# The last layer of a two-layer decoder as one block: time mix, memory read and feed forward interleaved batch by batch

## The chip, the cores and the metric

The kernel runs on one core of one Trainium2 chip. The metric is the device time of one launch in microseconds; of several runs the median is taken. The engines are named as the profile names them: PE (matmul, with PEld for its weight loads), DVE (vector), ACT (scalar, activation functions), POOL (GpSimd) and SP, which issues the transfers here. Each engine works through its own instructions strictly in the written order, and semaphores order the engines among each other.

## The reference, cut to what matters

The input is `x` of 4 batches by 256 tokens by 256 features, with 512 context tokens for each batch. Layer 0 (retention, attention over the context, mixture of experts) is not changed, apart from the last instructions of the mixture. Layer 1, which the change concerns, is:

```
xx  = concat(x[:, 1:2], x[:, :-1]) - x                       # neighbour difference along the tokens
k   = (x + xx * time_mix_k) @ Wk.T ; r = (x + xx * time_mix_r) @ Wr.T      # 352 wide
state_t = state_{t-1} * exp(-exp(time_decay)) + relu(k_t)    # a scan over 256 tokens of a batch
out = layernorm((state * r) @ Wv.T) * gamma + beta
x   = layernorm(x + out)
p   = softmax(where(mask, (x @ memory.T) / 16, -1e30)) ; x = layernorm(x + p @ memory)
g, u = e4m3(x) @ e4m3(w_gating[0]), e4m3(x) @ e4m3(w_gating[1])            # 1024 wide, bf16 out
x   = layernorm(x + e4m3(gelu(g) * u) @ e4m3(w_linear))
```

## The kernel before

The 1024 tokens lie in `X` as 8 tiles of 128 tokens (two tiles are a batch). `build` (L97) runs a chain of stages, each of which is a block of its own: all engines meet at its end. The stages that matter here are the last four.

- `mixture` (L1516) works on half of the tokens at a time. At its end `last_down` (L1695) writes the last expert's products into PSUM places that nothing else uses any more, DVE adds them in `combine` (L1857, L1872), and layer normalisation of tiles 4 to 7 (`SECOND`, L1933 to L1936) follows, in which POOL makes the reciprocal root (`Norm.rsqrt`, L1492) between DVE's statistics (L1485, L1489) and DVE's application (L1511). Meanwhile PE and ACT turn the time mix's weights (L1714, L1763, L1808 to L1811).
- `time_mix` (L1939) handles all tokens at once: PE turns them (L2008), ACT copies them out of PSUM (L2052), DVE makes the difference (L2077, L2078) and the two mixes (L2069), PE projects in blocks of 512 columns (L2019), ACT applies relu (L2056), DVE scans 1024 columns (L2095) and multiplies by r (L2099), PE makes the output (L2031), and DVE normalises twice. POOL adds the bias to the residual for all tiles in one instruction (L1993). PE also turns the memory tokens (L2041).
- `memory_read` (L2129) takes the tokens tile by tile: scores (L2193), mask, maximum and bias (L2259 to L2262), exponentials on ACT (L2240), turned probabilities (L2202, L2250), product with the memory (L2211), and the addition (L2266 to L2268).
- `feed_forward` (L2285) takes one chunk of 128 hidden features at a time for all 1024 tokens: gate and up products (L2369), ACT's three passes (L2391, L2395, L2397), and five DVE instructions (L2412 to L2420) that multiply gate and up and round the product to e4m3 precision: a power of two is cut out of the number's own exponent, scaled by `E4M3_BIG`, added in float32 (`af`) and subtracted again. Then PE multiplies by the last weights (L2379), for 256 tokens at a time.

In each of the last three stages PE begins only when the stage before has normalised its last tile, and DVE does the last normalisation with PE and ACT idle.

Of the kernel before, what the change touches and what calls it, by code (L numbers as in the profile page):

```python
# [30 lines left out]
E4M3_BIG, E4M3_LEAST = 1.5 * 2.0 ** 20, 2.0 ** -6  # L31

# [64 lines left out]
def build(nc, d, out):  # L97
    with ExitStack() as whole:
# [27 lines left out]
        with ExitStack() as middle:  # L126
# [1321 lines left out]
def time_mix_weights(d, sb, sem):  # L1448
# [5 lines left out]
    for m, name in enumerate(("L1_attn_Wk", "L1_attn_Wr")):  # L1454
# [3 lines left out]
                wvT=sb("mix_wvT", [P, len(HC), E]))  # L1458
# [57 lines left out]
def mixture(nc, d, g, moe, mix, mem, ffn):  # L1516
# [10 lines left out]
    with ctx:  # L1527
# [64 lines left out]
        s_xn = sem("last_tokens_normed")  # L1592
        s_mwp = sem("mix_weights_in_psum")
# [7 lines left out]
        SECOND = [range(t, t + 2) for t in range(CT, NT, 2)]  # L1601
# [9 lines left out]
        def _(pool):  # L1611
# [13 lines left out]
            for tiles in FIRST + SECOND:  # L1625
                norm.rsqrt(pool, tiles)

        @block.tensor
        def _(pe):
# [65 lines left out]
            def last_down(it):  # L1695
# [71 lines left out]
        def _(act):  # L1767
# [20 lines left out]
            for it in range(NI):  # L1788
                h_in(it, 0)
                for n in range(NE):  # L1790
# [23 lines left out]
        def _(dve):  # L1814
# [42 lines left out]
            def combine(it, n):  # L1857
# [3 lines left out]
                for t in range(CT):  # L1861
# [9 lines left out]
                    else:  # L1871
                        ins = nc.vector.tensor_tensor(out=x, in0=o, in1=x, op=ALU.add)  # L1872
                    ins.then_inc(s_c, 1)

# [18 lines left out]
            def final_norm(tiles):  # L1893
                norm.apply(dve, tiles, lambda t: X[:, t, :], lambda t: xt[:, t, :])
# [44 lines left out]
def time_mix(nc, d, g, mix, mem):  # L1939

    ctx = ExitStack()
    with ctx:
        def sb(name, shape, dt=F32):
            return ctx.enter_context(nc.sbuf_tensor("mix_" + name, shape, dt))

        def pb(name, shape, dt=F32):
            return ctx.enter_context(nc.psum_tensor("mix_" + name, shape, dt))

        def sem(name):
            return ctx.enter_context(nc.semaphore("mix_" + name))  # L1950

        X, ident, rows, bcol = g["X"], g["ident"], g["rows"], g["bcol"]
        NH = len(HC)
        wT, wvT = mix["wT"], mix["wvT"]
        dec = sb("dec", [P, NH])
        keep = sb("keep", [P, T])
        A = sb("A", [P, NH, T])
        xT = sb("xT", [P, EC, T])
        dx = sb("dx", [P, EC, T])
        xm = sb("xm", [P, 2, EC, T])  # L1960
        kk = sb("kk", [P, NH, T])
        st = sb("st", [P, NH, T])
        y = sb("y", [P, NT, E])
        xb = sb("xb", [P, NT, E])
        pV = pb("pV", [P, 2, 512])
        pX = pb("pX", [P, 2, 512])
        pK = pb("pK", [P, 2, 512])
        pR = pb("pR", [P, 2, 512])
        s_mTp = sem("memory_turned_in_psum")
        s_mT = sem("memory_turned")  # L1970
        s_dec = sem("decay_ready")
        s_keep = sem("keep_mask_ready")
        s_xTp = sem("xT_in_psum")
        s_xT = sem("xT_ready")
        s_xm = sem("mixed_ready")
        s_kp = sem("k_in_psum")
        s_kk = sem("k_relu_ready")
        s_rp = sem("r_in_psum")
        s_so = sem("output_ready")
        s_vp = sem("v_in_psum")  # L1980
        s_xb = sem("residual_ready")
        s_dve = sem("dve_chain")
        inner, norm = Norm(nc, g, lambda name: sem("inner_" + name)), Norm(nc, g, sem)
        block = ctx.enter_context(nc.Block())
        TB = T // 512
# [465 lines left out]
```

## Time and profile before

| what | us |
|---|---|
| median of 3 runs (907.66 to 908.76) | 908.57 |
| the profiled execution's own time | 912.64 |
| its span, first to last instruction | 910.9 |
| mean granted clock of PE over the span, as a share of 2.4 GHz | 0.868 |
| busy over the span: PE, DVE, ACT, POOL | 701.0, 726.8, 463.1, 321.7 |

The profile is one execution, and its own time is 1.7 us above its span and 4.1 us above the median of the runs. A difference worked out inside the span is therefore taken off the median. Times within the span are counted from its start. Granted clock 0.50 means 1.2 GHz, 1.00 means 2.4 GHz.

### The profile page before, as it was taken

The numbers are of one execution on the slowest core, as the hardware profiler recorded it, in microseconds if no ns is written. First come the engines' busy times: TensorE is split into PE (matmuls) and PEld (weight loads), VectorE is DVE, ScalarE is ACT, GpSimd is POOL, SyncE is SP. The second block draws the span as 40 slices with busy tenths as digits, with TensorE's granted clock in tenths as the row PEclk, the third lists the DMA queues.
The fourth block names the chain that finished last, engine by engine and source line by source line (L and its number), as shares of the span: only waits on it lengthen the run. The fifth ranks groups of instructions, "written<-read, shape, count | busy, mean of one in ns | idle before, by whom it ended". The sixth has DMA issues, their size and how long they took to land. (4 is left out here: it accounts for less than half of the span.)

```text
span 910.9 us, 14656 instructions
## 1 busy us (share of the span) xinstructions
PE 701.0 (77%) x4937; PEld 415.0 (46%) x4979; DVE 726.8 (80%) x1565; ACT 463.1 (51%) x536; POOL 321.7 (35%) x232
## 2 busy tenths in 40 slices
PE   5999998674767666667766768999999978759653
PEld 4677766452233333233323336556555543636312
DVE  1868678866999999899989994878576978737396
ACT  5143140453888888788878883323132321113471
POOL 4002213220777877677767763000000130200002
PEclk9999897977787878778788789999799988969786
DMA  6200001200555656455555557300000000000001
GB/s 195 83 25 1 0 1 53 63 1 13 106 110 104 108 103 108 95 99 109 101 97 102 108 103 204 111 1 0 1 0 1 1 0 1 0 1 0 1 0 47
DMA packets 153561, 51.40 MB, mean 56 GB/s; under 512 B 137662, under 2 KB 152602, under 8 KB 153498
## 3 DMA queue, kind: packets, MB, share of 16 engines
q1 hardware_dynamic: 152954, 50.11, 26.1%
q8 instruction: 30, 0.49, 0.2%
q10 hardware_dynamic: 544, 0.52, 0.2%
q14 instruction: 33, 0.27, 0.1%
HBM read 16.01 MB, written 1.05 MB: 19 GB/s over the span
## 5 line engine op out<-in xcount | busy, mean ns | idle before, releaser
L1298 DVE TENSOR_SCALAR_CACHE_REDUCE att_sc<-att_pS 128x1024 f32<-128x1024 f32 x256 | 310.2, 1216 | 5.5 <-ACT att_pr L1377 2.3
L1377 ACT ACTIVATE att_pr<-att_sc,att_nb,sq_all 128x2048 uint8<-128x2048 f32 x128 | 268.0, 2094 | 53.2 <-DVE att_nb L1310 53.1
L1198 POOL CAST att_pt<-att_pk 128x2048 bf16<-128x2048 uint8 x127 | 240.1, 1894 | 106.1 <-DMA att_pk<-att_pr 103.9
L1226 PE MATMUL att_pS<-kT,qT 128*128 128x512 bf16 x470 | 182.6, 471 | 101.9 <-DVE att_sc L1298 91.1
L1226 PEld LDWEIGHTS att_pS<-kT,qT 128*128 (+1 forms) x512 | 30.9, 101 | 184.5 <-issue 124.7
L1497 POOL TENSOR_SCALAR rstd<-mv 128x2 f32<-128x2 f32 (+2 forms) x25 | 6.0, 238 | 265.8 <-DVE mv L1489 265.7
L1237 PEld LDWEIGHTS att_pO<-V,att_pt 128*128 128x128 bf16 x2048 | 75.6, 101 | 46.2 <-issue 25.9
L1237 PE MATMUL att_pO<-V,att_pt 128*128 128x16 bf16 x2048 | 73.3, 172 | 2.4 <-POOL att_pt L1198 2.4
L1779 ACT ACTIVATE moe_h<-moe_pU,bcol 128x512 f32<-128x512 f32 x32 | 22.0, 687 | 96.1 <-PE moe_pU L1663 96.1
L1663 PE MATMUL moe_pU<-moe_xT,wup 128*128 128x512 f32 x128 | 61.9, 607 | 0.3 <-ACT moe_xT L1783 0.3
L1688 PE MATMUL moe_pE<-wdn,moe_hh 128*128 128x256 f32 x192 | 45.9, 382 | 3.7 <-DVE moe_xt L1869 3.7
L1688 PEld LDWEIGHTS moe_pE<-wdn,moe_hh 128*128 128x128 f32 x192 | 35.9, 190 | 21.0 <-issue 15.1
L1850 DVE SCALAR_TENSOR_TENSOR moe_az<-moe_pZ,bcol,moe_h 128x512 f32<-128x512 f32 x32 | 24.0, 749 | 26.9 <-ACT moe_tz L1797 26.7
L464 ACT ACTIVATE fr_oF<-fr_pA 128x256 f32<-128x256 f32 x16 | 6.2, 386 | 64.1 <-PE fr_pA L595 64.1
L853 DVE TENSOR_TENSOR fr_ret<-fr_pS,qT 128x768 f32<-128x768 f32 x32 | 30.6, 956 | 8.9 <-PE fr_pS L580 8.3
L1671 PE MATMUL moe_pZ<-moe_h,wsw 128*128 128x512 f32 x64 | 33.3, 602 | 0.9 <-DVE moe_az L1850 0.9
L1663 PEld LDWEIGHTS moe_pU<-moe_xT,wup 128*128 128x128 f32 x128 | 24.2, 195 | 21.0 <-issue 19.2
L370 POOL TENSOR_SCALAR fr_vs<-fr_vs 128x32 f32<-128x32 f32 x4 | 1.2, 310 | 91.8 <-DVE fr_vs L886 91.8
L1869 DVE SCALAR_TENSOR_TENSOR moe_xt<-moe_pE,moe_w,moe_xt 128x256 f32<-128x256 f32 x80 | 33.1, 476 | 0.5
L1797 ACT ACTIVATE moe_tz<-moe_pZ,moe_bswh 128x512 f32<-128x512 f32 x32 | 22.0, 687 | 19.8 <-PE moe_pZ L1671 19.8
L595 PE MATMUL fr_pA<-fr_ret,fr_vext 128*32 128x128 f32 x384 | 28.4, 285 | 1.1 <-DVE fr_ret L853 1.1
L582 PE MATMUL fr_pS<-fr_qs,fr_ks 32*128 32x256 f32 x128 | 24.0, 452 | 3.8 <-DVE fr_vext L844 3.2
(309 smaller groups left out, 1217.1 us busy)
## 6 DMA issues: line engine op xcount, KB each, us to landing
wdn<-in_ctx SPq DMA_DIRECT2D x4, 512.0 KB, 4.3
att_pk<-att_pr SPq DMA_TRANSPOSE x128, 3.1
ffn_wf<-in_L_ffn_w_gating SPq DMA_DIRECT2D x2, 1024.0 KB, 5.9
mem<-in_ctx SPq DMA_DIRECT2D x4, 512.0 KB, 9.3
ffn_wf<-in_L_ffn_w_linear SPq DMA_DIRECT2D x1, 1024.0 KB, 9.5
out<-X SPq DMA_DIRECT2D x4, 256.0 KB, 2.2
X<-in_x SPq DMA_DIRECT2D x1, 768.0 KB, 7.9
wup<-in_L_ffn_Wup SPq DMA_DIRECT2D x2, 384.0 KB
```

Source lines behind the costliest of these rows:

```text
L582: last = nc.tensor.matmul(pS[:, 2 * (p % 2) + b, 0:S], k[:, 0:P], q, start=True, stop=True)
L595: last = nc.tensor.matmul(pF[o, min(part, 1), :], vext[:, part // 2, h, :], r, start=(part < 2), stop=(part != 1))
L853: nc.vector.tensor_tensor(out=ret[:, p % 2, :, :], in0=pS[:, 2 * (p % 2):2 * (p % 2) + 2, 0:S + P], in1=D[:, h:h + 3:2, :], op=ALU.mult).t ...
L1198: nc.gpsimd.tensor_copy(pt[:, r, :].rearrange("p (j b q) -> p j b q", b=2, q=P), pk[:, r, :, :].bitcast(U8).rearrange("p j (q b) -> p j b ...
L1226: last = nc.tensor.matmul(pS[:, half, n * 512:(n + 1) * 512], qT[:, h, bass.ds((2 * i + c) * P, P)], kT[:, h // 2, k0:k0 + 512], start=Tru ...
L1237: last = nc.tensor.matmul(pO[:, c, h * HD:(h + 1) * HD], pt[:, u % R, k * P:(k + 1) * P], V[:, k, h * HD:(h + 1) * HD], start=(k == 0), st ...
L1298: nc.vector.tensor_scalar(sc[:, r, half * HK:(half + 1) * HK], pS[:, half, :], 1.0, None, ALU.mult, ALU.max, accum_out=mx[:, r, half:half ...
L1377: nc.scalar.activation(pr[:, r, :], sc[:, r, :], ACT.Exp, bias=nb[:, r:r + 1], scale=sq[:, bass.ds(gu, 1)], accum_out=den[:, c, h:h + 1]). ...
L1663: last = nc.tensor.matmul(pU[:, k % 2, :], wup[:, c, n, :], xT[:, it % 2, c, :], start=(c == 0), stop=(c == EC - 1))
L1671: nc.tensor.matmul(pZ[:, :], wsw[:, min(n, N), :], h0[:, k % 3, :], start=True, stop=True).then_inc(s_z, 1)
L1688: last = nc.tensor.matmul(o, hh[:, k % 4, t * P:(t + 1) * P], wdn[:, n, :], start=True, stop=True)
L1869: ins = nc.vector.scalar_tensor_tensor(out=x, in0=o, scalar=w[:, it % 2, t, n:n + 1], in1=x if n else X[:, ch * CT + t, :], op0=ALU.mult, ...
```

## The change

The three last stages become one block, `last_layer`. Its unit is a batch (2 tiles, 256 tokens), and the steps of the three stages for the four batches are written out one by one, in an order of its own on each engine, so that one batch's feed forward stands between other batches' scans, scores and normalisations. The turn and the mixes of batch 0 move into the mixture's end; the normalisation of tiles 4 to 7 moves out of the mixture into the new block. The rounding sum `af` becomes bf16, with a smaller constant, and covers two chunks of 256 tokens in each of two halves. Decays are copied into columns rather than multiplied by a mask, the scan covers the three hidden chunks of one batch in one instruction of 768 columns, and PSUM banks are shared: every turn goes through the one bank `pX`, `pY` is the bank of `pG`, `pV` that of the k products, `pO` that of the first scores.

```diff
+E4M3_BIG_BF16 = 1.5 * 2.0 ** 4
@@ build
-            time_mix(nc, d, g, mix, mem)
-            memory_read(nc, d, g, mem)
-        feed_forward(nc, g, out)
+            last_layer(nc, d, g, mix, mem, out)
@@ mixture, pool
-            for tiles in FIRST + SECOND:
+            for tiles in FIRST:
@@ mixture, tensor: last_down, and new turn_first
                 pe.wait_ge(s_h, k + 2)
+                pe.wait_ge(s_a, NI * NE)
+                turn_first()
                 for t in range(CT):
...
+            def turn_first():
+                pe.wait_ge(s_n0, 2)
+                for c in range(EC):
+                    for t in range(2):
+                        last = nc.tensor.transpose(pZ[:, c * 2 * P + t * P:c * 2 * P + (t + 1) * P], X[:, t, c * P:(c + 1) * P], ident[:, :])
+                last.then_inc(s_x0p, 1)
@@ mixture, tensor, after last_down
-            pe.wait_ge(s_c, CT * C7 * NI)
+            pe.wait_ge(s_c, CT * C7 * NI - 2)
             turn_mix(1, pX)
             pe.wait_ge(s_mw, 1)
-            pe.wait_ge(s_a, NI * NE)
+            pe.wait_ge(s_x0, 1)
@@ mixture, scalar, ahead of the weight copies
+            act.wait_ge(s_x0p, 1)
+            nc.scalar.activation(mix["xT"].rearrange("p c n -> p (c n)"), pZ[:, :], ACT.Copy).then_inc(s_x0, 1)
@@ mixture, vector
+                    if (it, n, t) == (NI - 1, N, 1):
+                        mix_first()
...
-            for tiles in SECOND:
-                final_stats(tiles)
-            for tiles in SECOND:
-                final_norm(tiles)
@@ last_layer, places
-        af = sb("af", [P, T])
+        af = sb("af", [P, 4 * S], BF16)
...
+        pX = pb("pX", [P, 512])
+        pK = pb("pK", [P, 3, 512])
...
+        pG = pb("pG", [P, 512])
+        pU = pb("pU", [P, 512])
+        pV, pO, pY = pK[:, 0, :], pS[:, 0, :], pG[:, :]
@@ last_layer, pool (residual of one batch, 128x512)
+                nc.gpsimd.tensor_tensor(out=xb[:, 2 * b:2 * b + 2, :], in0=xs(b), in1=row(rows, "L1_attn_ln_beta", 2), op=ALU.add).then_inc(s_xb, 1)
@@ last_layer, tensor
+            def product(b, m, hc, dst):
+                n = HC[hc]
+                for c in range(EC):
+                    last = nc.tensor.matmul(dst, wT[:, m, c, hc * P:hc * P + n], xm[:, m, c, :], start=(c == 0), stop=(c == EC - 1))
+                return last
...
+            def gate(b, j):
+                pe.wait_ge(s_x8, b + 1)
+                pe.wait_ge(*((s_gb, NP * b + j) if j else (s_yb, b)))
+                half(0, pG, b, j, s_g)
...
+            def linear(b):
+                pe.wait_ge(s_a8, 2 * b + 2)
+                pe.wait_ge(s_gb, NP * b + NP)
@@ last_layer, vector
+                chain(nc.vector.tensor_tensor_scan(flat(st), flat(A), flat(kk), 0.0, ALU.mult, ALU.add))
...
+                nc.vector.tensor_tensor(out=ab[:, :], in0=both(ge), in1=both(ub), op=ALU.mult).then_inc(s_ab, 1)
...
-                chain(nc.vector.tensor_scalar(am[:, :], am[:, :], E4M3_LEAST, E4M3_BIG, ALU.max, ALU.mult))
+                chain(nc.vector.tensor_scalar(am[:, :], am[:, :], E4M3_LEAST, E4M3_BIG_BF16, ALU.max, ALU.mult))
                 chain(nc.vector.tensor_tensor(out=af[:, :], in0=ab[:, :], in1=am[:, :], op=ALU.add))
```

The order on DVE, which the prediction follows (the number is the batch; in `soften` and `activations` the second one is the tile or the half):

```
constants, masks, entry_stats, scan 0, times_r 0, mixed 1, inner_stats 0, entry_normed 2, inner_normed 0, mix_added 0,
mix_normed 0, scan 1, mixed 2, times_r 1, soften 0 0, entry_normed 3, inner_stats 1, inner_normed 1, soften 0 1, mix_added 1,
scan 2, mix_normed 1, times_r 2, read_added 0, read_normed 0, mixed 3, soften 1 0, soften 1 1, inner_stats 2, inner_normed 2,
mix_added 2, mix_normed 2, activations 0 0, read_added 1, scan 3, read_normed 1, times_r 3, soften 2 0, activations 0 1,
inner_stats 3, soften 2 1, ffn_added 0, inner_normed 3, mix_added 3, mix_normed 3, read_added 2, activations 1 0, soften 3 0,
read_normed 2, activations 1 1, soften 3 1, ffn_added 1, ffn_normed 0, read_added 3, activations 2 0, read_normed 3,
activations 2 1, ffn_normed 1, ffn_added 2, activations 3 0, activations 3 1, ffn_added 3, ffn_normed 2, ffn_normed 3
```

On ACT the exponentials and the gelus come in this order, with copies between them: exp 0 0, exp 0 1, exp 1 0, exp 1 1, four gelus of batch 0, exp 2 0, exp 2 1, four gelus of batch 1, exp 3 0, exp 3 1, eight gelus of batches 2 and 3. PE begins with the r and k products of batch 0 and ends with the gate, up and linear products of batch 3, each linear product ahead of the next batch's first gate product.

## Rows read from the trace of the kernel before

**Rows 1.** Windows by stage: length, busy (instructions) of each engine, PE clock, DMA share, GB/s.
```profile
732.70:744.70 12.00, 8.97 (x43) 5.81 (x42) 9.17 (x26) 2.96 (x5) 1.89 (x4) 1.00 0.00 0
744.70:804.30 59.60, 42.08 (x144) 25.11 (x144) 44.15 (x82) 9.91 (x14) 12.99 (x19) 0.82 0.00 0
804.30:849.40 45.10, 37.55 (x144) 24.73 (x144) 25.02 (x72) 12.42 (x26) 3.99 (x8) 0.88 0.00 1
849.40:910.90 61.50, 32.53 (x144) 16.25 (x144) 40.54 (x68) 28.88 (x31) 5.20 (x8) 0.72 0.05 18
...
744.70:910.90 166.20, 112.15 (x432) 66.10 (x432) 109.70 (x222) 51.21 (x71) 22.18 (x35) 0.80 0.02 7
```
**Rows 2.** Timeline, the mixture's end and the time mix's start: start, us, engine, line.
```profile
739.61 0.76 DVE L1872 TENSOR_TENSOR moe_xt<-moe_pU,moe_xt 128x256 f32<-128x256 f32 x2
...
743.74 0.74 DVE L1511 TENSOR_SCALAR X<-moe_xt,mv,rstd 128x256 f32<-128x256 f32 x2 [0.29 <-POOL rstd L1500]
...
744.78 1.77 PE L2008 MATMUL mix_pX<-ident,X 128*128 128x128 f32 x8 [2.87 <-PEq L1527]
...
745.81 4.51 POOL L1993 TENSOR_TENSOR mix_xb<-X,rows 128x2048 f32<-128x2048 f32 x1
...
747.64 2.70 DVE L2077 TENSOR_TENSOR mix_dx<-mix_xT 128x4 f32<-128x4 f32 x1 [3.17 <-ACT mix_xT L2052]
...
752.98 6.49 PE L2019 MATMUL mix_pK<-mix_xm,mix_wT 128*128 128x512 f32 x8 [3.35 <-DVE mix_xm L2069]
```
**Rows 3.** Groups by form, DVE, 744.7 to 910.9: count, busy, mean ns, idle before.
```profile
L2419 DVE TENSOR_TENSOR ffn_af<-ffn_ab,ffn_am 128x1024 f32<-128x1024 bf16 x8 | 9.8, 1226 | 0.3
...
L2412 DVE TENSOR_TENSOR ffn_ab<-ffn_ge,ffn_ub 128x1024 bf16<-128x1024 bf16 x8 | 5.5, 686 | 12.8 <-ACT ffn_ub L2397 12.8
...
L2112 DVE SCALAR_TENSOR_TENSOR mix_y<-mix_y,rstd,mix_xb 128x256 f32<-128x256 f32 x8 | 3.5, 482 | 0.1
...
L2085 DVE TENSOR_SCALAR mix_A<-mix_keep,mix_dec 128x1024 f32<-128x1024 f32 x2 | 1.5, 750 | 0.0
```
**Rows 4.** Timeline, PE at full clock: start, us for all of the count.
```profile
759.31 3.60 PE L2019 MATMUL mix_pR<-mix_xm,mix_wT 128*128 128x512 f32 x8
...
784.26 5.36 PE L2031 MATMUL mix_pX<-mix_wvT,mix_st 128*128 128x256 f32 x24
...
789.46 1.04 PE L2041 MATMUL mix_pK<-ident,mem 128*128 128x128 f32 x8
```
**Rows 5.** Windows, PE alone: length, busy (instructions), clock, DMA share, GB/s.
```profile
752.90:756.00 3.10, 3.02 (x4) 0.50 0.00 0
...
870.00:880.00 10.00, 5.85 (x24) 1.00 0.00 0
...
885.00:894.40 9.40, 0.79 (x2) 0.50 0.00 0
...
900.00:903.00 3.00, 2.85 (x27) 1.00 0.00 0
```
**Rows 6.** Timeline, ACT: a table load, and two copies back to back.
```profile
741.95 0.60 ACT L1810 ACTIVATE mix_wvT<-moe_pE 128x512 f32<-128x512 f32 x1
...
742.45 0.37 ACT L1811 ACTIVATE mix_wvT<-moe_pZ 96x256 f32<-96x256 f32 x1
...
858.58 1.28 ACT L2395 ACT_TABLE_LOAD   x1
...
859.88 1.06 ACT L2395 ACTIVATE ffn_ge<-ffn_gb 128x1024 bf16<-128x1024 bf16 x1
```
**Rows 7.** Timeline: a normalisation's way through POOL, and the last one of the kernel.
```profile
797.30 0.25 DVE L1489 BATCH_NORM_AGGREGATE mv<-stats 128x2 f32<-128x6 f32 x2
...
797.94 0.71 POOL L1500 TENSOR_TENSOR rstd<-rstd,neghalf 128x2 f32<-128x2 f32 x1
...
798.69 0.73 DVE L1511 TENSOR_SCALAR X<-mix_y,mv,rstd 128x256 f32<-128x256 f32 x2 [1.14 <-POOL rstd L1500]
...
907.60 0.73 DVE L1511 TENSOR_SCALAR X<-X,mv,rstd 128x256 f32<-128x256 f32 x2 [0.61 <-POOL rstd L1500]
```

More of the change, by code:

```diff
@@ L2372, in _, with turn @@
-            for gi, tiles in enumerate(G):
-                if gi >= 2:
-                    pe.wait_ge(s_yb, gi - 1)
-                for t in tiles:
+            def turn(b, done, free, n):
+                if free is not None:
+                    pe.wait_ge(free, n)
+                for c in range(EC):
+                    for t in range(2):
+                        last = nc.tensor.transpose(pX[:, c * S + t * P:c * S + (t + 1) * P], X[:, 2 * b + t, c * P:(c + 1) * P], ident[:, :])
+                last.then_inc(done, 1)
@@ new lines, in _ @@
+            read(0)
+            turn_mixed(1, s_xT, 3)
+            outputs(2)
+            scores(1, 0)
+            turn_read(0, s_x2, 2)
+            scores(1, 1)
+            gate(0, 0)
+            turn_memory(2, 0, s_x8, 1)
+            up(0, 0)
+            gate(0, 1)
+            project_r(3)
+            turn_probabilities(1, 0)
+            gate(0, 2)
+            turn_probabilities(1, 1)
+            up(0, 1)
+            turn_memory(2, 1, s_mT, 5)
+            read(1)
+            up(0, 2)
@@ new lines, in _ @@
+            project_k(3)
+            turn_mixed(2, s_mT, 6)
+            gate(0, 3)
+            up(0, 3)
+            scores(2, 0)
+            scores(2, 1)
+            turn_read(1, s_x2, 3)
+            outputs(3)
+            linear(0)
+            turn_memory(3, 0, s_x8, 2)
+            turn_probabilities(2, 0)
+            gate(1, 0)
+            turn_probabilities(2, 1)
+            up(1, 0)
+            gate(1, 1)
+            read(2)
+            turn_memory(3, 1, s_mT, 7)
+            up(1, 1)
@@ new lines, in _ @@
+            gate(1, 2)
+            turn_mixed(3, s_mT, 8)
+            up(1, 2)
+            gate(1, 3)
+            scores(3, 0)
+            up(1, 3)
+            turn_read(2, s_x2, 4)
+            scores(3, 1)
+            turn_probabilities(3, 0)
+            linear(1)
+            turn_probabilities(3, 1)
+            gate(2, 0)
+            up(2, 0)
+            gate(2, 1)
+            read(3)
+            up(2, 1)
+            gate(2, 2)
+            up(2, 2)
+            gate(2, 3)
+            up(2, 3)
@@ L2383, in _ @@
+            turn_read(3, s_x8, 3)
+            linear(2)
+            gate(3, 0)
+            up(3, 0)
+            gate(3, 1)
+            up(3, 1)
+            gate(3, 2)
+            up(3, 2)
+            gate(3, 3)
+            up(3, 3)
+            linear(3)
         @block.scalar
         def _(act):
-            for b in range(TB):
-                act.wait_ge(s_xTp, b + 1)
-                nc.scalar.activation(x8[:, :, b * 512:(b + 1) * 512], pX[:, :, :], ACT.Copy, saturate=False).then_inc(s_x8, 1)
@@ new lines, in _ @@
+            exps(1, 0)
+            gate_taken(0, 1)
+            memory_turned(2, 0)
+            exps(1, 1)
+            up_taken(0, 0)
+            gelu(0, 0)
+            probabilities_turned(1, 0)
+            probabilities_turned(1, 1)
+            gelu(0, 1)
+            memory_turned(2, 1)
+            up_taken(0, 1)
+            gate_taken(0, 2)
+            up_taken(0, 2)
+            relu_tail(3)
+            relu(3)
+            turned_again(2)
+            up_taken(0, 3)
+            gelu(0, 2)
@@ new lines, in constants, with entry_stats, entry_normed @@
+            def constants():
+                dve.wait_ge(s_dec, 2)
+                for hc in range(NH):
+                    last = nc.vector.tensor_copy(A[:, hc, :], dec[:, hc:hc + 1].broadcast_to([P, S]))
+                chain(last)
+                chain(nc.vector.memset(A[:, :, 0:1], 0.0))
+            def entry_stats():
+                for b in range(2, B):
+                    entry.stats(dve, tiles(b), xtile)
+            def entry_normed(b):
+                entry.apply(dve, tiles(b), xtile, xtile, done=s_xn)
```

879 lines of the change are left out of this document (497 added, 382 removed).

## The prediction

> **What bounds the kernel now.** I read the windows by stage first [rows 1]. From the time mix's first instruction to the end are 166.2 us, and no engine fills them: DVE is busy 109.7 us, PE 112.2, ACT 51.2. Over the three stages DVE is idle for 15.5, 20.1 and 21.0 us; PE in the last one for 29.0. So this stretch is bound by handing over, stage by stage, not by an engine. The timeline shows where the time goes [rows 2]: the mixture's last normalisation ends at 744.48, PE starts at 744.78, and its first product comes at 752.98, 8.2 us later, with turn, copy, difference and mix one after the other. The last row of the end [rows 7] shows the drain: the last application ends at 908.33, and the store takes the 2.57 us to the span's end.
>
> PE's clock belongs to this. PE worked at full clock while its groups came close together, even in the gate and up stretch where it was busy 5.85 of 10 us; it ran at 1.2 GHz (0.50) at the start of a stage, after it had idled at the border, and where the rounding let it work only 0.79 of 9.4 us [rows 5].
>
> **The change, part by part: DVE's work.** It carries the sum, since it is the busiest engine of the last stage and its order is the tightest.
> - Rounding. Two adds on 128x1024 take 1226 ns each because `af` is float32; the bf16 product of the same size takes 686 [rows 3]. 16 x 0.54 = 8.6 us less. That the sum drops to the short one is my choice: the nearest row has the same operation, shape and types. The other bound is no gain at all.
> - Difference and mixes. One difference took 2.70 us for 4 columns, because it stood until POOL's addition of 4.51 us had ended, at 750.32 [rows 2]. Batch 0's share moves to the mixture, the others cost about 0.85 (differences) and 4 x 0.44 = 1.76 (half of an 0.88 pair like L2112, whose single instructions show 482 ns [rows 3]) for each batch: 2.9 us less in the block.
> - Decays: three of 750 ns [rows 3] become three short copies and a small memset, bounded by 0.16 and 0.42 each; I take 0.3: 1.2 us less. Reciprocals and validity halve their 16 instructions of 0.16: 1.3 less. Scan: the same 3072 columns: nothing. Product with r: four pairs instead of six: 0.3 more. Moved in from the mixture: statistics and application of tiles 4 to 7, 2.0 + 1.5 = 3.5 more.
>
> 109.7 - 8.6 - 2.9 - 1.2 - 1.3 + 0.3 + 3.5 = 99.5 us. Chained instructions stand some 0.04 us apart (0.3 idle in 8 [rows 3]); for some 130 of them that is 5. DVE needs 104.5 us.
>
> **PE's work**, from rows at full clock [rows 4] and from the last 27 bf16 products of 256 columns in 2.85 us [rows 5]: projections 96 x 0.223, outputs 48 x 0.223, reads 64 x 0.223, scores 32 x 0.45, 27 groups of four turns at 0.52, 192 bf16 products at 0.106: 95 us. Each is below DVE, if the clock stays up; at 1.2 GHz it would be 190. ACT: copies of 512 columns follow each other every 0.50 [rows 6]; its 51.2 us [rows 1] grow by four table loads (below) and the fixed part of more and shorter copies to some 60, hidden. POOL: 22 normalisations of about 1 us [rows 7] and four additions, under 30 us, hidden but for what DVE waits.
>
> **ACT's tables.** Between exponentials and gelus the trace shows one load, 1.28 us, at the first gelu [rows 6]; the written order changes between them five times, so five loads, 6.4 us. ACT has room for them; where a gelu is the next thing DVE needs, up to all of one shows. The Trainium skill (ScalarE: Activation LUTs, Table sets: the hidden batching unit) advises doing all calls of one set before changing, and speaks against this order; it prices a switch at about 2.66 us, the drain included. The row has no such drain: the gelu began 0.02 us after the load [rows 6]. By the page's price the five would take 13.3 us and the total would come some 7 later.
>
> **The mixture's end.** The turn of batch 0 stands ahead of the last products, with waits on the first two normalised tiles (done about 737.3, before PE arrives) and on the last expert's product; 0.52 us of turns delay what is queued behind, the last products and the weight turns. DVE gives two additions, then `mix_first`, 2.55 us, then the other two, queued behind its wait: 739.3 + 0.75 + 2.55 + 0.76 = 743.4, against 744.48 before. The block begins at about 743.65, a gain of 1.1, and two further borders of 0.3 go.
>
> **What DVE waits for.** I walked the three orders side by side with these durations.
> - Head: batch 0's 24 product instructions start at 1.2 GHz, 0.41 each (half of 6.49/8 [rows 2]), the last ones faster; relu ends 9.0 us after the block's start; DVE waits 0.5 for the decays and has 6.75 of work until then. Wait 2.25.
> - POOL: from statistics to application are 1.14 us (797.55 to 798.69 [rows 7]). Eight times DVE stands with nothing, or too little, in between: 7.3.
> - Arrivals from PE and ACT in the middle (outputs of batches 0 and 1, read of batch 0, first activations, first y): 2.5.
> - Drain. `pY` is `pG`'s bank, so linear, copy of y, and the next batch's gate stand in line, and with batch 3 nothing else is left. Waits at y of batch 1 1.6, read of batch 3 3.1, y of batch 2 2.5, activations of batch 3 2.7 + 0.6, y of batch 3 2.6: 13.1.
> - Corrections: POOL's additions of batches 1 to 3, 1.13 each by a quarter of 4.51, may hold DVE as in rows 2: between 0 and 3.4, I take 1.5. Low clock in the drain, where PE is as sparse as in the rounding stretch: between 0 and 3, I take 1.5. Copies closer together than my 0.60: -1.5.
>
> **The sum**: 743.65 + 104.5 + 2.25 + 7.3 + 2.5 + 13.1 + 1.5 = 874.8; with 2.57 for the store 877.4, against 910.9. That is 33.5 less, and off the median 875.
>
> The output transfers are the same four, on the same queue; each now goes when its batch is done, and only the last is on the path.
>
> **Rivals.**
> 1. DVE-bound. Arrivals and POOL are covered better than my walk has it, and the drain shrinks to the last chain: waits of 8 instead of 26.6: 856. For it: much of the work is independent. Against: the line through `pG` does not depend on durations. 0.14.
> 2. PE's clock drops often. Each group now waits for one bank's copy. If the mean is 0.78, about that of the three stages now (0.72 to 0.88 [rows 1]), PE's 95 become 122; half of its 35 idle us in my walk stay, and 7 follow the last product: 743.65 + 122 + 17.5 + 7 = 890, or 888 off the median. Against: the gate stretch kept 1.00 with PE busy 59% [rows 5]. The Trainium skill (TensorE: Matmul & The Clock Gate, A second HAM failure mode: psum-queue depth-cycling) tells of a kernel whose short idles between groups, at cycling PSUM banks, made the clock swing; by that rule this rival would be the likeliest. The gate stretch here, which cycles two places in just that way, does not bear it out. 0.17.
> 3. The batches don't overlap: the change doesn't do what it says, as the shared banks and strict orders make each step wait for the one before. Then only the rounding's 8.6 and some 3 at borders are left: 897. Against: in the walk DVE is over 85% busy until batch 3. 0.05.
> 4. Slower: the clock stays at 1.2 GHz for nearly all the block. 95/c + 17 has to exceed the 167 between 743.65 and the old end, so from a mean below 0.63; at 0.50 it ends at 743.65 + 190 + 17 = 951, or 948 off the median. Only the sparsest stretches were there. 0.03.
>
> **How the numbers follow.** The forecast, 866 to 884, holds 0.60; with the rivals 0.99, and 0.01 for no change. Leaving out the lower half of the first rival, the upper edge of the second, and the third and fourth leaves 861 to 892 for 8 in 10. A measurement tells from no change what differs by 0.2%, 1.8 us. Faster: 0.60 + 0.14 + 0.17 + 0.05 = 0.96; slower 0.03; the same 0.01.
>
> **What would show it.** First product within 0.5 us of the block's start, about 743.7; sums in bf16 near 0.69 us for 128x1024; DVE busy near 99 in the block and over 80% of it until batch 3's read; five table loads of 1.28; waits of about 1.1 on POOL; in the last 25 us DVE waiting for y and gelus. It is wrong if DVE's waits in the middle exceed 10 us, if the granted clock of the block is under 0.85, if the sums stay at 1.2 us, or if ACT, not DVE, ends the chain before the drain.

## The result, and the profile after

| | before | changed |
|---|---|---|
| median, us (4 runs each) | 908.66 (907.66 to 915.34) | 875.67 (874.8 to 876.81) |
| profiled execution: own time / span | in the table of before | 876.81 / 875.1 |
| first product of the block to the span's end | (no such block) | 135.28 |

The ratio is 0.9623, 95% interval 0.9575 to 0.967: 33.0 us less, where 33.5 were forecast. The time lies in the range, 0.7 us above the forecast. Run again on another chip, the changed kernel stood at 0.9635 (0.9573 to 0.9698) of before. The ratios, here and below, leave out runs more than 1.5% above the fastest of the same kernel.

The windows of the changed kernel show the block from its first product to the end, then its middle, then its drain (length, busy time and instructions of PE, weight loads, DVE, ACT and POOL, clock, DMA share, GB/s).

```profile
739.82:875.10 135.28, 104.31 (x540) 75.37 (x540) 99.54 (x236) 58.84 (x110) 27.16 (x41) 0.92 0.03 9
...
769.82:799.82 30.00, 29.70 (x161) 24.02 (x160) 23.45 (x61) 13.95 (x28) 8.57 (x12) 1.00 0.00 1
...
849.82:875.12 25.30, 12.42 (x62) 7.18 (x60) 10.60 (x24) 7.49 (x14) 1.96 (x4) 0.70 0.10 32
```

Against the last line of [rows 1], DVE's work fell from 109.70 to 99.54 us, and the 166.2 us of three stages became 135.3. The second line is the one to stop at: for 30 us PE is busy 29.70 at full clock, DVE only 23.45. Over the whole block, too, PE is busy longer than DVE, 104.31 us to 99.54, with its clock at 0.92. In the drain no engine is busy for half the time, and PE's clock is 0.70.

The head, in the timeline (start, us, engine, line; in brackets the idle time before, and what ended it):

```profile
729.05 0.69 PE L1705 MATMUL moe_pX<-bd,moe_wT 8*128 8x256 f32 x2
...
739.82 5.39 PE L2156 MATMUL last_pK<-mix_xm,mix_wT 128*96 128x256 f32 x24 [1.20 <-PEq L1527]
...
740.05 1.26 POOL L2082 TENSOR_TENSOR last_xb<-X,rows 128x512 f32<-128x512 f32 x1
...
740.27 1.60 DVE L2522 COPY last_A<-last_dec 128x256 f32<-128x256 f32 x3 [1.01 <-ACT last_dec L2404]
...
745.25 0.60 ACT L2349 ACTIVATE last_kk<-last_pK 128x512 f32<-128x512 f32 x1 [3.07 <-PE last_pK L2156]
...
747.24 1.73 DVE L2545 TENSOR_TENSOR_SCAN last_st<-last_A,last_kk 128x768 f32<-128x768 f32 x1
...
750.07 2.86 PE L2182 MATMUL last_pK<-mix_wvT,last_st 128*128 128x256 f32 x12 [1.62 <-DVE last_st L2551]
...
759.35 0.74 DVE L1511 TENSOR_SCALAR X<-last_y,mv,rstd 128x256 f32<-128x256 f32 x2 [1.14 <-POOL rstd L1500]
...
761.49 3.37 PE L2192 MATMUL last_pS<-memT,last_xT 128*128 128x512 f32 x4 [0.69 <-ACT last_xT L2355]
...
769.95 0.76 DVE L1485 BATCH_NORM_STATS2 stats<-last_pK 128x6 f32<-128x256 f32 x2 [2.61 <-PE last_pK L2182]
```

The first line is the mixture's last expert. Its counterpart in the kernel before is at 732.77 (L1703), 3.72 us later in the span: up to there the two run the same instructions, and before had PE at 0.50 for some 9 us of the mixture. From this mark to the end it is 178.1 us before and 146.05 after, 32.1 less. The block's 24 first products run at full clock (0.22 each), and the scan, at 747.24, finds its data ready: ACT's last relu ended at 745.85. DVE was the later one, and PE waited for it at 750.07. In nine profiles (this one, e2, e4, e6, e7 and e9 to e12) these first output products begin 10.25 or 10.26 us after the block's first product, also where e9 and e12 give PE more to do before them; up to here DVE sets the pace.

The rounding, by form (count, busy us, mean ns, idle before):

```profile
L2613 DVE TENSOR_TENSOR last_af<-last_ab,last_am 128x1024 bf16<-128x1024 bf16 x8 | 5.5, 692 | 0.3
L2616 DVE TENSOR_TENSOR last_a<-last_af,last_am 128x1024 bf16<-128x1024 bf16 x8 | 5.5, 691 | 0.3
```

ACT's tables and the drain, in the timeline:

```profile
791.49 0.59 ACT L2388 ACTIVATE last_ub<-last_pU 128x512 bf16<-128x512 f32 x1
792.10 1.28 ACT L2394 ACT_TABLE_LOAD   x1
793.39 0.63 ACT L2394 ACTIVATE last_ge<-last_gb 128x512 bf16<-128x512 bf16 x1
...
834.23 0.69 DVE L2622 TENSOR_TENSOR X<-last_yb,X 128x512 f32<-128x512 bf16 x1 [1.36 <-ACT last_yb L2400]
...
839.93 0.17 DVE L2593 RECIPROCAL last_den<-last_den 128x2 f32<-128x2 f32 x1 [3.32 <-PE last_pS L2206]
...
846.11 0.66 PE L2129 MATMUL last_pX<-ident,X 128*128 128x128 f32 x4 [2.86 <-DVE X L1511]
...
849.09 3.60 PE L2233 MATMUL last_pG<-ffn_w,last_a 128*128 128x256 bf16 x16 [2.32 <-DVE last_a L2616]
...
853.35 0.69 DVE L2622 TENSOR_TENSOR X<-last_yb,X 128x512 f32<-128x512 bf16 x1 [3.55 <-ACT last_yb L2400]
...
858.42 0.69 DVE L2609 TENSOR_TENSOR last_ab<-last_ge,last_ub 128x1024 bf16<-128x1024 bf16 x1 [3.31 <-ACT last_ge L2394]
...
868.80 0.69 DVE L2622 TENSOR_TENSOR X<-last_yb,X 128x512 f32<-128x512 bf16 x1 [4.21 <-ACT last_yb L2400]
...
871.79 0.73 DVE L1511 TENSOR_SCALAR X<-X,mv,rstd 128x256 f32<-128x256 f32 x2 [0.60 <-POOL rstd L1500]
```

There are three loads at L2394 and two at the exponentials' line, 1.28 us each; ACT worked up to 0.02 us before the one shown and from 0.01 us after it. The five waits of the drain are the ones forecast, in the order forecast; they add up to 15.75 us. The 16 linear products of batch 2 took 3.60 us, half the speed of 2.4 GHz.

### The profile page after: what moved, and what is told of

It is laid out like the page before. It is cut to its first block and busy times, and to the rows that moved or that the text cites. A ratio compares the mean times of both kernels' runs of the same rounds, so it can differ in the third digit from the quotient of the medians.

```text
span 875.1 us, 15009 instructions
## 1 busy us (share of the span) xinstructions
PE 692.5 (79%) x5049; PEld 423.5 (48%) x5091; DVE 715.5 (82%) x1573; ACT 471.5 (54%) x576; POOL 325.3 (37%) x234
## 5 line engine op out<-in xcount | busy, mean ns | idle before, releaser
L1376 ACT ACTIVATE att_pr<-att_sc,att_nb,sq_all 128x2048 uint8<-128x2048 f32 x128 | 268.0, 2094 | 53.3 <-DVE att_nb L1309 53.3
L1225 PE MATMUL att_pS<-kT,qT 128*128 128x512 bf16 x470 | 185.2, 477 | 100.0 <-DVE att_sc L1297 90.5
L1497 POOL TENSOR_SCALAR rstd<-mv 128x2 f32<-128x2 f32 (+2 forms) x25 | 8.4, 337 | 213.4 <-DVE mv L1489 213.3
```

The lines of the kernel that those rows point to most:

```text
L1225: last = nc.tensor.matmul(pS[:, half, n * 512:(n + 1) * 512], qT[:, h, bass.ds((2 * i + c) * P, P)], kT[:, h // 2, k0:k0 + 512], start=Tru ...
L1376: nc.scalar.activation(pr[:, r, :], sc[:, r, :], ACT.Exp, bias=nb[:, r:r + 1], scale=sq[:, bass.ds(gu, 1)], accum_out=den[:, c, h:h + 1]). ...
```

## The experiments

The single times of one kernel differ by up to 19 us. In the profiled executions most of such a difference comes from falls of PE's clock in the mixture, which are there in some executions and not in others (last section). So small effects are read from the profile, from the block's first product to the span's end. The changed kernel, profiled twice, took 135.28 and 135.20 there. One fall touches the block too: in five experiments (e2, e4, e5, e8, e10) the 12 output products of batch 0 took 4.4 to 4.6 us in place of 2.86, some 1.6 more, which is named where it counts. Each experiment has one profile, so a difference of 1 to 2 us read there is one execution against one or two.

| experiment | first product to end, us | median, us | before on that chip | ratio, 95% interval |
|---|---|---|---|---|
| e1 rounding alone, on before | | 901.87 | 908.87 | 0.9926 (0.9886 to 0.9966) |
| e2 wide sum | 145.6 | 887.68 | 908.87 | 0.975 (0.9696 to 0.9803) |
| e3 plain order | 183.7 | 926.23 | 908.87 | 1.0204 (1.0139 to 1.0269) |
| e4 one table | 136.85 | 881.87 | 908.87 | 0.9667 (0.9602 to 0.9732) |
| e5 first turn in the block | (below) | 882.92 | 909.0 | 0.9703 (0.9646 to 0.976) |
| e6 PE busy in the drain | 135.0 | 883.48 | 909.0 | 0.9656 (0.9585 to 0.9727) |
| e7 own place for y | 130.9 | 874.71 | 909.0 | 0.9622 (0.9561 to 0.9684) |
| e8 no root | 135.0 | 885.43 | 909.0 | 0.9721 (0.9663 to 0.9779) |
| e9 memory turned early | 133.4 | 876.61 | 908.74 | 0.9595 (0.9526 to 0.9663) |
| e10 own place and PE busy | 129.8 | 872.81 | 908.74 | 0.9535 (0.946 to 0.9609) |
| e11 changed again | 135.2 | 880.01 | 912.96 | 0.9635 (0.9573 to 0.9698) |
| e12 e9 and e10 together | 127.85 | 869.66 | 912.96 | 0.9571 (0.9509 to 0.9632) |

**e1: the rounding alone, on the kernel before.**

```
-        af = sb("af", [P, T])
+        af = sb("af", [P, T], BF16)
...
-            chain(nc.vector.tensor_scalar(am[:, :], am[:, :], E4M3_LEAST, E4M3_BIG, ALU.max, ALU.mult))
+            chain(nc.vector.tensor_scalar(am[:, :], am[:, :], E4M3_LEAST, E4M3_BIG_BF16, ALU.max, ALU.mult))
```

> The three old blocks with only the sum of the rounding in bf16. Theory (my term for the rounding, 16 x 0.54 us): DVE sets the pace of the gate and up stretch, so the time falls by most of 8.6 us, to about 901. Rival (ACT sets the pace of that stretch: two copies and a gelu for each chunk are about 2.9 us, near DVE's pace of before): the gain is 5 us or less, 904 or more. Both: the sum takes 0.69 us for 128x1024.

The median fell by 7.0, with an interval of 3 to 10. The profile is sharper. In the timeline the last stage's first turns stand here at:

```profile
845.64 1.39 PE L2361 MATMUL ffn_pX<-ident,X 128*128 128x128 f32 x8 [4.25 <-PEq L2134]
```

To the span's end at 898.9 that is 53.3 us; in the kernel before the same row is 61.4 us ahead of its end:

```profile
849.48 1.94 PE L2360 MATMUL ffn_pX<-ident,X 128*128 128x128 f32 x8 [4.25 <-PEq L2133]
```

The stage lost 8.2 of the 8.6 us that the sum gives, so DVE had set its pace. Nearly no more was to be had there: DVE's chunks now follow each other every 2.97 us (869.76, 872.73, 875.71), ACT's every 2.92.

**e2: the new block with the wide sum.**

```
-        af = sb("af", [P, 4 * S], BF16)
+        af = sb("af", [P, 4 * S])
...
-        E4M3_LEAST, E4M3_BIG_BF16
+        E4M3_LEAST, E4M3_BIG
```

> The new block with the sum of the rounding in float32 again. Theory (DVE's work carries the sum of the block, and the rounding lies on the path): 16 x 0.54 = 8.6 us more, 884 or somewhat over. Rival (the roundings of the middle fall into waits of DVE that are there anyhow, so only those of the drain count): 3 to 5 us more, 879 to 881. Both: the sum takes 1.22 us, and DVE's busy time grows from 99.5 to about 108.

The sums took 1224 ns again. The block took 145.6 us, 10.35 more; 1.5 of that are the output products of batch 0 at the lower clock. What is left, 8.8 us, is the price of all 16 sums (16 x 0.53): in the block, too, the rounding lies on the path. They begin 58 us after the first product.

**e3: the same operations in a plain order.** All four lists, for each step and quarter, come from one sequence:

```
step s: time mix of batch s, read of batch s-1, feed forward of batch s-2, each in four parts;
PE, ACT, DVE and POOL each issue what is theirs of it, in that order
```

> The same operations in one block, but each engine issues them in one plain order that is the same for all: step s runs the time mix of batch s, the read of batch s-1 and the feed forward of batch s-2, quarter by quarter. Theory (the searched order carries part of the gain: DVE's waits of 30 us for 99.5 us of work are few because other work stands between a request and its answer): a plain order waits at each quarter, 25 to 60 us more, 900 to 935, so all or most of the block's gain is lost. Rival (any order that has the batches overlap does it): up to 15 us more, 876 to 891.

The windows from its first product to the end (columns as above):

```profile
734.88:918.60 183.72, 122.29 (x540) 85.82 (x540) 103.62 (x236) 61.63 (x112) 25.19 (x41) 0.83 0.02 6
```

The same work takes 48 us longer, and the kernel as a whole is 1.4 to 2.7% slower than the three blocks of before. DVE's busy time grew by 4.1, to 103.6; PE's rose to 122.3 with its clock at 0.83. So one block is no gain by itself: in this plain order it loses, and the order decides. Other plain orders were not run. Rival 3 of the prediction, at 897, had priced a bad order too low by some 29 us.

**e4: no change of tables.**

```
-    ACT.Gelu_apprx_tanh
+    ACT.Tanh
```

> A tanh stands in place of the gelu in the new block, which leaves the gelu out of the computation, so that ACT needs no change of tables between exponentials and gelus. Theory (a load is 1.28 us, and only those show after which DVE is waiting for a gelu, two or three of the five): 1 to 4 us less, 872 to 875. Rival by the Trainium skill's price (ScalarE: Activation LUTs, Table sets: the hidden batching unit; about 2.66 us for a switch with the drain): up to 13 us less, 863. Second rival (ACT is off the path everywhere): no change.

The block took 136.85, 1.57 more, and the whole of it is in the output products of batch 0; behind them every wait of DVE is as in the changed kernel, to 0.01 us, the waits for gelus (3.31) and for y (1.36, 3.55, 4.22) included. No load lies on the path: the second rival. The last load comes at 837.11, ahead of a gelu that DVE does not need before 842.

**e5: the first turn back in the block.**

```
@@ mixture
-                turn_first()
...
-                        mix_first()
@@ last_layer, each list begins with
+            turn_tokens(0)
+            turned(0)
+            mixed(0)
```

> The turn of batch 0, its copy, difference and mixes go back from the mixture's end into the block. Theory (they are hidden in the mixture at a cost of 1.1 us less than nothing, and in the block DVE waits for each of them): turn 0.5, copy 0.9, difference 0.4 and four mixes 1.8 stand in front of the first product, of which 1 us is given back by the shorter end of the mixture: 2 to 4 us more, 878 to 880. Rival (PE then meets the block cold, as at the old border, and the first products run at half clock): 5 to 8 us more, 881 to 884. Second rival (the middle absorbs it): less than 1 us more.

```profile
742.03 7.98 PE L2130 MATMUL last_pK<-mix_xm,mix_wT 128*96 128x256 f32 x24 [3.24 <-DVE mix_xm L2491]
```

From the mixture's last expert to the first product there are 14.2 us in place of 10.8, and PE, which has now idled 3.24 us, takes 7.98 us for the 24 products in place of 5.39. From that mark to the end it is 150.5 us against 146.05: 4.4 more, between the two first answers, and the half clock of the rival is there for about half of the 24 products. So the moved turn gave more than the 1.1 us of its term in my sum: it kept PE at work over the border.

**e6: PE kept busy in the drain.**

```
+            def keep_busy(n):
+                for _ in range(n):
+                    nc.tensor.matmul(pS[:, 1, :], wb[:, 0, 0:P], wb[:, 1, 0:512], start=True, stop=True)
...
+            keep_busy(20)
             linear(2)
...
+            keep_busy(24)
             linear(3)
```

> Extra products that nothing reads (20 ahead of the linear products of batch 2, 24 ahead of those of batch 3, into a free half bank) keep PE at work while it would stand idle in the drain. Theory (the granted clock of 0.50 to 0.58 there is what makes 16 linear products take 3.4 to 3.6 us in place of 1.9, and the gates 1.0 in place of 0.6, all on the path): the linear products take 1.9 us, and the time falls by 3 to 5 us, 871 to 873. Rival (the clock does not follow these products, or they stand in the way of the line): no change or up to 3 us more.

```profile
851.62 6.17 PE L2239 MATMUL last_pS<-ffn_w 128*128 128x512 bf16 x20
857.62 1.91 PE L2233 MATMUL last_pG<-ffn_w,last_a 128*128 128x256 bf16 x16
860.31 0.60 PE L2214 MATMUL last_pG<-last_x,ffn_w 128*128 128x256 fp8e4 x4 [0.78 <-ACT last_yb L2406]
...
865.65 5.34 PE L2239 MATMUL last_pS<-ffn_w 128*128 128x512 bf16 x24
870.83 1.91 PE L2233 MATMUL last_pG<-ffn_w,last_a 128*128 128x256 bf16 x16
```

The clock followed: the linear products took 1.91 us in place of 3.6, the gates 0.60 in place of 1.01. But the first 20 extra products ran at the low clock themselves and stood in front of the linear products for 3.5 us after their data were there; DVE's wait for that y grew from 3.55 to 5.38, while the waits for the gelus and the last y fell from 3.31 and 4.21 to 2.17 and 3.18. In sum 0.3 us less. The mechanism is right, the place of the first group was wrong.

**e7: a place of its own for y of batch 2.**

```
-        pV, pO, pY = pK[:, 0, :], pS[:, 0, :], pG[:, :]
+        pV, pO = pK[:, 0, :], pS[:, 0, :]
+        pY = lambda b: pS[:, 1, :] if b == 2 else pG[:, :]
@@ tensor
-            linear(2)
             gate(3, 0)
             up(3, 0)
             gate(3, 1)
             up(3, 1)
+            linear(2)
```

ACT's copy of that y and DVE's addition move behind the first gelus and the first activations of batch 3 in the same way.

> The linear products of batch 2 get a bank of their own instead of the gate's, and two gate and up groups of batch 3 are issued ahead of them; ACT and DVE take them in that order. Theory (the one bank for gate and y sets the drain: linear, copy of y, next gate in line): the activations of batch 3 begin one linear product and one copy earlier, 3 to 6 us less, 870 to 873. Rival (the drain is set by the read of batch 3 and by ACT's gelus, 8 of them at 0.55 us and their copies; the line moves but does not shorten): within 1 us of 875.7.

130.9 us, 4.4 less, as the theory had it: the wait for y of batch 2 is gone, and that for the gelus fell from 3.31 to 2.40:

```profile
849.34 0.69 DVE L2610 TENSOR_TENSOR last_ab<-last_ge,last_ub 128x1024 bf16<-128x1024 bf16 x1 [2.40 <-ACT last_ge L2395]
```

The line of linear, copy of y and next gate set this part of the drain. Two things changed here, the bank and the order that goes with it; the new order with the old bank was not run, so what the bank alone is worth stays open. The ratio, 0.9622, can't tell e7 from the changed kernel (0.9623); the gain rests on the profile.

**e8: no root.**

```
-        dve.wait_ge(self.s_rd, self.n_app)
+        dve.wait_ge(self.s_mv, self.n_app)
+        nc.vector.tensor_scalar(g["rstd"][:, a:b], g["mv"][:, a:b, 1], 0.0, 0.05, ALU.mult, ALU.add).then_inc(self.s_rd, 1)
+        dve.wait_ge(self.s_rd, self.n_app)
```

> In the block the reciprocal root of each normalisation is left out of the computation: DVE writes a constant in one small instruction of its own instead of waiting for POOL's two. Theory (ten waits of DVE for POOL, 9.6 us in all, lie on the path): 9.6 us less, 18 small instructions of about 0.2 us with their wait more, net 4 to 7 us less, 869 to 872. Rival (DVE would have waited for PE or ACT at those places anyhow, and the waits only move): less than 2 us less.

The windows of its middle, 30 to 60 us after the first product:

```profile
767.67:797.67 30.00, 29.70 (x161) 24.02 (x160) 24.69 (x67) 14.07 (x29) 1.27 (x1) 1.00 0.00 1
```

All 9.6 us of waiting for POOL are gone, DVE's busy time grew by 4.15, and the block took 135.0: 0.25 us gained, where some 5.45 would have come if all the waits had lain on the path. Of the 4.15, 2.9 are the 18 small instructions, and 1.08 were lost at the start, where POOL, with no roots to make, did its second addition at once and held a second copy of the decays (last section); the outputs of batch 0 began that much later, 11.33 us after the first product in place of 10.25. Without that the gain would be 1.3 us at most. (The low clock that had met four score products of batch 0 in the changed kernel, 3.37 us for 1.9, met the outputs ahead of them here, 4.54 for 2.86, so that is hardly a difference.) The starts of PE's groups after the first product, from the timelines, show where the time stayed:

| us after the first product | outputs 1 | outputs 2 | outputs 3 | linear 1 | linear 2 | linear 3 |
|---|---|---|---|---|---|---|
| changed | 27.33 | 41.32 | 67.41 | 91.46 | 109.27 | 124.82 |
| e8 | 27.72 | 41.81 | 66.75 | 91.51 | 109.36 | 124.92 |
| e9 | 25.84 | 39.55 | 65.65 | 89.70 | 107.51 | 123.07 |

From outputs 1 to outputs 2 both kernels take 14.0 to 14.1 us: the row above shows PE at the same 161 products for 29.70 of 30 us, with and without POOL. From outputs 2 to 3 e8 gained 1.15 us and lost them again by the linear products of batch 1, where DVE now waits for ACT (1.84, the activations of batch 0) and for PE's scores (1.02). My sum had eight of the waits for POOL as 7.3 us of the path. Most of that they are not.

**e9: the memory turned early.** If PE sets the pace of the middle, taking PE's work out of it has to help:

```
             turn_memory(0, 1, s_mT, 1)
+            turn_memory(1, 0, s_mT, 2)
             outputs(0)
+            turn_memory(1, 1, s_mT, 3)
             project_r(1)
+            turn_memory(2, 0, s_mT, 4)
             project_k(1)
```

The three leave their later places, and ACT's copies move with them.

> Three of the eight turns of the memory go from the middle of the block to its head, where PE stands idle between 745.6 and 752.8, and ACT's copies of them with it. The theory now is that from 30 to 60 us after the first product PE, at 29.7 busy of 30 us and full clock, sets the pace, so that DVE's waits for POOL there cost nothing: three turns of 0.44 us less in it, and a little from PE's clock where it fell to 0.74 after the idle head: from the first product to the end 1.3 to 3 us less than the 135.3 of the changed kernel. Rival (DVE with its waits for POOL sets the pace there, as my sum had it): 0 to 0.5 us less.

133.4 us, 1.85 less, in the range of the theory; but the table above says it otherwise than I expected. 1.49 of it are there by outputs 1, where one turn is gone and the score products of batch 0 now run at full clock:

```profile
774.93 3.70 PE L2192 MATMUL last_pS<-memT,last_xT 128*128 128x512 f32 x8 [0.69 <-ACT last_xT L2355]
```

Eight take 3.70 us here, where four took 3.37 before. PE's head is denser here; e12, with the same head, shows 3.70 again, while in the seven profiles with the changed kernel's head (this leaves out e3, e5 and e8) the first four took 3.35 to 3.57. The turn that is gone between outputs 1 and 2 gave 0.28 of its 0.44, where PE is full; the one gone between outputs 2 and 3 gave nothing (26.09 and 26.10), where PE idles for 2.4 of 8 us (804 to 812). So more of PE's work sets the pace only as far as the next place where PE idles, and the clock was, by these rows, the larger part of the gain.

**e10, e11 and e12: the gains together.** e10 is e7 with 12 extra products ahead of `turn_read(3)` and 20 ahead of `linear(3)`, written into `pK[:, 2, :]`; e12 has the moves of e9 as well; e11 is the changed kernel.

> The bank of its own for y of batch 2, and extra products that nothing reads where PE then stands idle: 12 ahead of the turn of batch 3, 20 ahead of its linear products, in a bank that is free by then. Theory (the bank gave 4.4 us; the low clock in the drain costs another 1.7 us at the last linear products and about 1 at the first gates of batch 3, as long as the extra products stand in idle time only): 6 to 7.5 us less than the changed kernel from the first product to the end, 127.8 to 129.3. Rival (they fill idle time but what they speed up is waited for elsewhere, as when they stood ahead of the linear products of batch 2): 4 to 5 us less, the bank alone.

> The changed kernel itself, once more, beside the run that follows. From the first product to the end 135.3 us, or 136.9 where PE's clock falls already in the products of batch 0's outputs (they took 2.86 us for 12, and 4.4 in three of the experiments). Total 875 to 880: the part ahead of the block, which no experiment touches, ended between 724 and 742 us in the profiles so far.

> The memory's early turns, the bank of its own for y of batch 2, and the extra products in the drain, together. Theory (they act in separate stretches, so their gains add up): 1.9 and 5.4 to 7 us less than the changed kernel, 126.4 to 128 from the first product to the end, and 7 to 9 us less in the median of the same chip. Rival (the earlier middle only meets the drain sooner, so that the first gain is lost there): 5.5 us less.

e10 took 129.8 us, 5.4 less, after it had lost 1.55 in the output products of batch 0; the wait for the gelus fell to 1.49, that for the last y to 2.71. Without that loss it would be 7.0 less and within its theory, but the run alone does not prove it. e12 took 127.85, 7.4 us less than the changed kernel, at the lower end of what its theory gives. It lost some 1.4 us at the score products of batch 3:

```profile
827.59 3.27 PE L2193 MATMUL last_pS<-memT,last_xT 128*128 128x512 f32 x4
```

The same four took 1.88 in e9 and in the changed kernel. PE had idled for 2.76 us before the turn ahead of them here, and for 2.75 and 2.76 there, where the clock stayed at 1.00. With that, the parts add up: 1.85 and 7.0 are 8.85, and 7.4 and 1.4 are 8.8. Its median on the chip that it shares with e11 is 869.66 against 880.01, 10.35 less, more than the 7 to 9 expected. Against before the ratio is 0.9571 to the changed kernel's 0.9635; the intervals overlap, so that e12 is the better one rests on the profiles, one of e12 and two of the changed kernel.

## Why the prediction was right, and where only its sum was

The mechanism was right: the handing over at three borders went, the rounding became cheaper, and what was left was one block with a drain. By its steps, where the changed profile has 132.70 us from the first product to DVE's end and the sum had 131.15 (874.8 - 743.65):

- **Start of the block.** 743.65 forecast; 739.82 + 3.72 = 743.54 on the scale of before. Right.
- **DVE's work.** 99.5 forecast, 99.54 measured; sums 0.69 us. In it are 0.9 us that are no work: of the three copies of decays two took 0.28 us, near the 0.3 forecast, and the first 1.19, held by POOL (below).
- **Gaps.** 5 forecast, 3.1 measured.
- **Head.** 2.25 forecast. Only 1.01 came, for the decays; the last relu ended 6.0 us after the start, not 9.0, and DVE had work until 7.4. The step that failed is the clock: the products ran at full clock, since the turns of the weights and of batch 0 kept PE at work to within 1.2 us of them. e5 shows the other case.
- **POOL.** 7.3 forecast in eight waits, 9.6 measured in ten. As entries of an account of DVE's time they are there; as a cost they were wrong, for all but 1.3 us at most (e8).
- **Middle.** 2.5 forecast, 3.7 measured, 2.6 of it at one place: PE had been sparse in the head, its clock fell to 0.50 between 762.8 and 764.8, four score products took 3.37 us at 761.5, and the outputs of batch 1 came late.
- **Drain.** 13.1 and 1.5 for the low clock forecast, 15.75 measured: 1.36 for 1.6, 3.32 for 3.1, 3.55 for 2.5, 3.31 for 2.7 + 0.6, 4.21 for 2.6. The waits for y are the ones that were sized too small: by 2.7 us together. Their linear products took 3.60 and 3.42 us, mostly at 1.2 GHz, and 1.92 at 2.4; the 1.5 for the low clock was meant for this.
- **POOL's port.** 1.5 forecast, for the additions of batches 1 to 3. Beside those DVE lost little: the longest instruction took 585 ns where 482 is usual. Most of what DVE ran there takes one operand from PSUM. The wait of [rows 2] came back beside the addition of batch 0 instead, 0.91 us at the first copy of decays, ahead of a scan that DVE was the last to be ready for. Against this stood the 1.5 that I took off for closer copies.

The errors are -1.2 and -1.9 against +2.3, +1.2 and +1.15, 1.5 us of 131 in sum. That they cancel is luck. The sign that DVE is busy for over 80% until batch 3's read came true (79.55 of 96.79 us to 836.61), but it did not set DVE apart: PE was busy for 84.68 of them. And the 1.8 us that was to tell a change from none is too fine: four runs of before alone reach from 907.66 to 915.34.

The step that was right in number and wrong as an explanation is "DVE's work carries the sum". It does from 58 us on, where e2 found each added microsecond at the end. It does, too, up to the outputs of batch 0, 10 us after the first product. Between the two it is PE's groups, and the copies and applications between them, that set the pace: from outputs 1 to outputs 2 PE is full, and ahead of them its clock matters (e9). I had put PE's work at 95 us and left it at that, as a total below DVE's 104.5. It came to 104.31, with the clock at 0.92, as much as DVE's sum; by stretches it is above DVE's just there (29.70 to 23.45).

The rivals: the first (856) fell by the drain. The second (888) fell by the clock, 0.92 for the block and 1.00 from 768 to 844; by the Trainium skill (TensorE: Matmul & The Clock Gate, A second HAM failure mode: psum-queue depth-cycling) it would have been the likeliest, and the trace does not bear that out: the gate and up groups cycle two banks here with short idles between them and kept 1.00 where PE had other work around them. Where PE stood idle for 2.9 and 2.3 us around one short turn, ahead of `linear(2)`, the clock fell to 0.50. The third did not come true, and e3 shows that it was the third that held the danger, not the fourth. The price of a table load was the row's: 1.28 us, with ACT at work up to 0.02 us before the load at 792.10 and from 0.01 us after it. The Trainium skill (ScalarE: Activation LUTs, What ACT_TABLE_LOAD costs) has 2.66 us for a switch with its drain; the rows show no drain. e4 took all five away and gained nothing, so neither price lies on the path here.

## What to carry to other kernels

An account of one engine's busy time and waits can come out right and still not say what to mend: ten waits for POOL, 9.6 us, were worth 1.3 at most, and one bank of its own for 512 columns, with the order that it allows, was worth 4.4. Putting stages into one block is no gain in itself: the same operations in a plain order took 48 us more than in the searched one, and more than the three blocks. Fill PE's idle stretches of 2 to 3 us with work that is due anyhow, or with products that nothing reads, since after some of them it ran at half clock (idles of 0.4 us between gate and up products left it at 1.00); but only with such work as ends before the next product's data are there.

## What was unexpected in the hardware

**PE's clock falls while PE is busy without a pause.** At the end of a chunk of the mixture, in e11, PE (windows: length, busy, clock):

```profile
600.00:605.00 5.00, 4.43 (x23) 1.00 0.00 0
605.00:610.00 5.00, 4.99 (x14) 0.78 0.01 3
610.00:615.00 5.00, 5.00 (x11) 0.50 0.00 0
615.00:620.00 5.00, 5.00 (x10) 0.70 0.00 0
620.00:625.00 5.00, 5.00 (x17) 1.00 0.01 2
```

and in its timeline:

```profile
605.01 0.69 PE L1692 MATMUL moe_pE<-bd,moe_wT 8*128 8x256 f32 x2 [0.57 <-DVE moe_hh L1868]
...
608.91 1.21 PE L1692 MATMUL moe_pE<-bd,moe_wT 8*128 8x256 f32 x2
...
615.08 3.34 PE L1665 MATMUL moe_pU<-moe_xT,wup 128*128 128x512 f32 x4
```

What runs there are products over 8 rows (L1692) between products over 128 (L1693, L1694); PE waited 0.57 us before them and is then busy 5.00 of 5 us (by modelled ends of the products), and the clock is 0.50 until the up products have gone on for some time. It happened at two ends of a chunk in e11, at one in the kernel before, at three in e2, and at none in the first profile of the changed kernel, at the same instructions. Each costs 4.9 us: from the first such product of one chunk's end to that of the next it is 47.7 us in place of 42.8. The last expert came at 738.92 in e11, at 729.05 in the first profile. In e2, e9 and e10 the clock fell once more at the mixture's own end, again at such products, and the block began 3.3 us later. This is most of the difference between the profiled executions; of the other runs there is no profile. Why in one and not in the other stays open.

**POOL and DVE hold each other: POOL's small instructions stand still while DVE scans, and DVE's copies while POOL adds.**

```profile
802.87 1.73 DVE L2545 TENSOR_TENSOR_SCAN last_st<-last_A,last_kk 128x768 f32<-128x768 f32 x1
803.04 1.57 POOL L1497 TENSOR_SCALAR rstd<-mv 128x2 f32<-128x2 f32 x1 [6.28 <-DVE mv L1489]
804.69 0.71 POOL L1500 TENSOR_TENSOR rstd<-rstd,neghalf 128x2 f32<-128x2 f32 x1
```

An instruction of 0.22 us took 1.57 and ended as the scan did; the second half of a root, usually 0.72, took 2.11 at 776.79 and ended 0.5 us after the scan beside it. The scan reads two tensors. It is the reverse of what the prediction feared, POOL's addition holding DVE. That came as well, in the head: POOL's addition ran from 740.05 to 741.32, and the first copy of decays, begun at 740.27, ended at 741.47, after 1.19 us where the two that follow took 0.28 each. In e8 two additions follow each other, and two copies were held:

```profile
737.90 2.55 POOL L2104 TENSOR_TENSOR last_xb<-X,rows 128x512 f32<-128x512 f32 x2
...
738.12 2.68 DVE L2544 COPY last_A<-last_dec 128x256 f32<-128x256 f32 x3 [1.01 <-ACT last_dec L2426]
```

They took 1.20 and 1.36 us, and the third 0.28. The Trainium skill (SBUF — State Buffer, SBUF: two separate sides) has the two engines share a pair of ports that one of them locks for a whole instruction, which agrees with these rows.
